# A delta-rule attention and mixture-of-experts kernel: the state product ahead of the first level of the triangular inverse

### What is the reference?

```python
def step(Sst, inp):
    q_t, k_t, v_t, a_t, b_t = inp
    Sst = Sst * a_t[..., None, None]
    kv = jnp.einsum('bhd,bhde->bhe', k_t, Sst)
    delta = (v_t - kv) * b_t[..., None]
    Sst = Sst + jnp.einsum('bhd,bhe->bhde', k_t, delta)
    o_t = jnp.einsum('bhd,bhde->bhe', q_t, Sst) * scale
    return (Sst, o_t)
...
o = rms_norm(o) * o_norm_w * jax.nn.silu(gate)
return o.reshape(b, s, H * DV) @ Wo
...
x = x + h
m = ln_scale * rms_norm(x)
y = jnp.square(jax.nn.relu(m @ W_fc)) @ W_proj
return x + y
...
logits = xf @ gate_W.T        # routing of the second layer
```

### What was edited?

In each step of the loop TensorE issues `state_k` before `level_t(L0)` and not behind it, and VectorE runs `state_in`, which evicts `state_k`, before its own `level_t(L0)`, which masks what TensorE's wrote. The instructions, their data and their banks are the same.

```diff
@@ -1753,8 +1753,8 @@   (VectorE)
 
             def step(t, p, more, ahead, tail):
                 f, q = t + 1, 1 - p
+                state_in(t, p)
                 level_t(t, L0)
-                state_in(t, p)
                 if more:
                     k_sum(f)
                 level_x(t, L0)
@@ -2035,9 +2035,9 @@   (TensorE)
 
             def step(t, p, more, ahead, tail):
 
+                state_k(t)
+                level_t(t, p, L0)
                 f, q = t + 1, 1 - p
-                level_t(t, p, L0)
-                state_k(t)
                 if more:
                     project(f, q, 3)
                 level_x(t, L0)
```

### What does the profiler show before the change?

How to read it: one execution, slowest core, us unless ns; L and a number is a source line. 1 busy time by engine, 2 the same in 40 slices (tenths; PEclk the granted TensorE clock), 3 DMA queues, 4 the chain that set the end, 5 groups by cost and what they waited for, 6 DMA issues and landing times.

```text
span 2590.6 us, 53221 instructions
## 1 busy us (share of the span) xinstructions
PE 2435.4 (94%) x16411; PEld 2210.1 (85%) x16411; DVE 1642.2 (63%) x3875; ACT 1124.7 (43%) x2351; POOL 914.4 (35%) x2106
## 2 busy tenths in 40 slices
PE   4599999999999999999999999877679999999998
PEld 4488899999999999999999999866569999999887
DVE  6456666666666666666666666447757666766554
ACT  2243344344344344434434434235555554555442
POOL 0134344344344344344344334200034434344432
PEclk9889999999999999999999999885689999999999
DMA  5301110110111111111111110269844545454430
GB/s 180 95 22 26 33 32 23 34 32 23 34 30 24 32 32 24 32 32 24 32 32 24 32 32 22 62 209 304 280 139 155 180 153 173 156 171 158 138 127 20
DMA packets 229961, 218.16 MB, mean 84 GB/s; under 512 B 130028, under 2 KB 204144, under 8 KB 220688
## 3 DMA queue, kind: packets, MB, share of 16 engines
q1 hardware_dynamic: 177360, 185.63, 22.8%
q0 software_dynamic: 11280, 29.31, 3.9%
q10 hardware_dynamic: 41264, 2.51, 1.0%
HBM read 164.65 MB, written 54.53 MB: 85 GB/s over the span
## 4 chain that ended last, share of the span: by engine, by line
PE 87%; DVE 6%; DMA 2%; issue 2%; ACT 1%; SPq 1%; ACTq 0%; POOL 0%; DVEq 0%; POOLq 0%
PE ps_front L765 13%; PE ps_back L1950 11%; PE ps_inva L765 8%; PE ps_invb L765 8%; PE ps_back L765 8%; PE ps_back L2011 5%; PE ps_inva L1916 4%; PE ps_back L1994 4%; PE ps_invb L1933 4%; PE ps_front L1896 4%; PE ps_back L2019 4%; PE ps_invb L1944 2%; PE ps_front L1889 2%; PE ps_invb L1935 1%; PE ps_inva L1918 1%
## 5 line engine op out<-in xcount | busy, mean ns | idle before, releaser
L628 DVE TENSOR_TENSOR w_lo<-w_raw,w_hi 128x512 fp32r<-128x512 f32 x288 | 189.6, 686 | 4.1 <-ACT w_hi L717 0.2
L765 PE MATMUL ps_back<-w_hi,eh_hi 128*128 128x256 f32 x624 | 180.0, 288 | 3.1 <-DVE eh_lo L638 3.1
L1224 POOL TENSOR_SCALAR xrow_v<-bag 128x1 f32<-128x1 f32 x31 | 7.0, 227 | 496.4 <-DVE bag L1741 496.4
L765 PE MATMUL ps_back<-w_lo,eh_hi 128*128 128x256 f32 x624 | 176.4, 283 | 0.0
L765 PE MATMUL ps_back<-w_hi,eh_lo 128*128 128x256 f32 x624 | 176.4, 283 | 0.0
L717 ACT ACTIVATE w_hi<-w_raw 128x512 fp32r<-128x512 f32 x288 | 169.6, 626 | 0.0
L1728 DVE TENSOR_TENSOR oT<-oT 128x512 f32<-128x512 f32 x64 | 44.3, 692 | 172.3 <-ACT oT L1385 172.3
L729 ACT ACTIVATE sact<-ps_inva 128x512 f32<-128x512 f32 (+1 forms) x96 | 49.6, 517 | 237.1 <-PE ps_inva L765 237.1
L1368 ACT ACTIVATE yi<-ps_invb 128x512 f32<-128x512 f32 x128 | 71.1, 623 | 183.6 <-PE ps_invb L1944 183.5
L765 PE MATMUL ps_inva<-xT_hi,w_hi 128*128 128x512 f32 (+1 forms) x384 | 135.4, 353 | 1.7 <-DVE xT_lo L633 1.7
L1598 DVE SCALAR_TENSOR_TENSOR aP<-ps_front,nbh,dT 128x256 f32<-128x256 f32 x256 | 111.1, 479 | 39.7 <-PE ps_front L1896 39.7
(11 more groups left out here) (392 smaller groups left out, 7195.4 us busy)
## 6 DMA issues: line engine op xcount, KB each, us to landing
w_raw<-wts_d SPq DMA_DIRECT2D x72, 1024.0 KB, 5.1
wts_d<-prep SPq DMA_DIRECT2D x96, 256.0 KB, 3.9
dT<-alphaT_d SPq DMA_DIRECT2D x32, 512.0 KB, 3.8
prep<-L_ffn_W_gate_dram SPq DMA_DIRECT2D x32, 256.0 KB, 3.3
prep<-L_ffn_W_up_dram SPq DMA_DIRECT2D x32, 256.0 KB, 3.8
prep<-L_ffn_W_down_dram SPq DMA_DIRECT2D x32, 256.0 KB, 4.8
x_all<-L_attn_x_dram SPq DMA_DIRECT2D x4, 1024.0 KB, 9.9
hTr<-hT_d SPq DMA_DIRECT2D x32, 128.0 KB, 2.0
```

Of the source, the lines that this page charges most:

```text
L628: V.tensor_tensor(piece(w_lo[p], m).bitcast(F32R), piece(w_raw, m), piece(w_hi[p], m), ALU.subtract).then_inc(split[n], 1)
L765: ins = MM(out_, w[a].bitcast(F32R), x[b].bitcast(F32R), start=start and n == 0, stop=stop and n == 2)
```

### How fast was the old version?

| | us |
|---|---|
| time, median of 3 runs | 2589.91 (2587.92 to 2592.32) |
| the profiled execution | 2592.32, span 2590.6 |
| TensorE busy | 2435.4 (94%) |
| VectorE busy | 1642.2 (63%) |
| ScalarE busy | 1124.7 (43%) |
| GpSimd busy | 914.4 (35%) |

### Did it help?

The edit cost 0.52% of the run time.

The changed kernel takes 2602.89 us (median, 2597.47 to 2603.93), the kernel before 2588.91 us (2582.78 to 2592.32) in the same comparison: ratio 1.0052, 95% interval 1.0029 to 1.0077. The change makes the kernel slower by about half a per cent: 14.0 us between the medians, 7.5 to 20 us by that interval. The time lies in the forecast range.

What follows compares the result with a forecast made beforehand. TensorE was taken as the limit in the loop's 31 steps; 30 uncovered returns of the logits bank at 0.53 us each add 15.9 us, giving 2606 us, range 2599 to 2613 (slower 0.91).

Steps and rivals of the forecast that it cites:

- the way logits -> VectorE's copy -> `state_k`: Loop steps: state_k must await VectorE's logits copy from ps_back0; level's products covered this before, nothing does after; 0.53 us.
- The price of one step: Per step: copy ends 916.89, return adds 0.06, state_k starts near 916.95 instead of 916.42: 0.53 us of empty TensorE.
- VectorE's swap harmless: VectorE, second order: state_in (2.16 us) first, masks end by about 921.3; level_x needs them near 922, so no second wait.
- 30 x 0.53 = 15.9 us: Copies before 1700 us, one ahead of each state_k from the third tile on: 30 bubbles of 0.53 us, 15.9 us.
- TensorE is the limit in all 31 steps: Loop over tiles: TensorE busy 800 of 800 us between 600 and 1400 us, without later idle time to recover the loss.
- The strongest way to the other side: Earlier state_in relieves a hidden wait, last steps' slack absorbs the bubble: time stays near 2591 us; no change 0.06.

### Why was the prediction right, and what its sum left out?

**The cause.** The forecast said that the first half of `state_k` writes the PSUM bank in which the routing logits of the tile before lie, and that the level's products, which used another bank, had been covering the way logits -> VectorE's copy -> `state_k`. That is what happened. The changed kernel took 2602.89 us against 2588.91 (ratio 1.0052), and the trace has one new wait, TensorE's for the logits copy: 29 times between 180 and 1640 us, 10.8 us in all, once in each step. With half of a projection, three matmuls, moved between the logits and `state_k`, the wait disappeared; the step took 49.29 us in the new order and 49.30 in the old with the same projection cut (kernels 2594.53 and 2595.76 us). From the first logits copy to the thirtieth these two took 1428.9 and 1428.1 us, where the changed kernel took 16.8 us more than the one before. So what costs is the uncovered return of one bank, and not the order of the products.

**The price of one step.** The forecast put 0.53 us on it: from where the next group had started (916.42) to the end of the copy plus 0.06 us. That path came out as forecast: `state_k` starts 0.88 us behind the logits products' start (921.30 to 922.18), forecast 0.89. But the step grew by more, from 48.96 to 49.56 us, 0.60 (0.58 in the median step). Behind the gap `state_k` takes 2.05 us instead of 1.84. The forecast had counted the run-out of the logits products in its 0.53, but not the slower start of the group behind the gap, and so this term of its sum was 0.05 to 0.07 short.

**The second half of the change.** The forecast called VectorE's swap harmless, because TensorE's `project` between the level's products and `level_x` leaves time for both. No second wait came, but the swap does more than no harm. With TensorE's half of the change alone the kernel took 2616.13 us (ratio 1.0112 to a kernel before of 2584.92 in that comparison), a step 49.93 us: VectorE then idles for the mask, does `state_in` late, and the transposes of `tail_o` start late and run longer. The swap on VectorE recovers 0.37 us in each step, 0.34 in the median step. Alone, against TensorE's old order, it cost 20 us (2605.40 us, ratio 1.0074), as the mask came 0.31 us too late for `level_x`.

**The count and the sum.** The forecast summed 30 x 0.53 = 15.9 us to 2606; the medians differ by 14.0, with 7.5 to 20 us open by the interval, so the whole kernel's time alone could not tell 0.53 from 0.60. That the sum came near is partly luck, as what it missed went both ways. From the first logits copy to the thirtieth the profiled executions took 1421.37 us (229.4 to 1650.77) and 1438.18 us (226.9 to 1665.08): +16.8 us for 29 returns, 0.58 each. The thirtieth return stands in the last step of the loop. There `level_x` waits for a DMA of the inverse's blocks anyway, and the chain of the kernel after goes past the logits, their copy and `state_k`:

```profile
1663.11 0.45 PE ps_back L2026 x2
...
1667.09 5.97 DMA y<-xy_d
1673.11 3.67 PE ps_invb L1933 x16
```

TensorE's wait for that load fell from 2.4 to 0.7 us, so the last return (0.26 us of waiting) hides in it. The step of the forecast that failed is therefore that TensorE is the limit in all 31 steps and pays for all 30 returns in full: true for 29, not for the last, where TensorE was no longer saturated in the kernel before either (of the 40 slices of its span the third to the 25th are at nine tenths or more, and the 26th, 1619 to 1684 us, at eight). Rightly read, the sum is 29 x 0.58 = 16.8.

The rest lies outside. The load of the blocks took 6.80 us before and 5.97 after, 0.83 less; but the products behind it (L1933) took 3.67 us for 2.98, with a granted clock of 0.50, its lower level, from 1665 to 1680 us, after TensorE had been busy for 1.99 of the 5 us from 1660 on; in the same step before it was 0.56 to 0.76 between 1650 and 1670. A later load of prepared weights on the chain took 6.36 us before and 4.62 after, 1.74 less. And the first logits copy came 2.5 us earlier, so that the kernel after was 14.3 us behind at the thirtieth, and the spans differ by 11.6. Those 2.5 us need not belong to the change: between 130 and 150 us the granted clock was 0.79 before and 0.88 after. With TensorE's half alone, which has the same order on TensorE, the first copy came at 228.8, and over all six traces it came between 222.1 us, with a granted clock of 1.00 in that stretch, and 229.4, with 0.79. One trace of each kernel does not settle it.

**The strongest way to the other side**, an earlier `state_in` that relieves a hidden wait, with the bubble lost in the slack of the last steps, did not come about: no wait of that kind was there before. The slack of the last step took in one return of 30, and the earlier `state_in` mends what TensorE's half would otherwise break (0.34 us in a step).

The Trainium skill, "PSUM — Partial Sum Buffer", section "PSUM bank collisions raise a hardware error", asks for semaphores by bank and quadrant and not by address. The logits take 8 columns of the bank and `state_k` writes all 512, so both overlap here in any case; no run tried to drop the wait.

### What carries over to other kernels?

When two groups on a saturated engine change places, write down for each the bank it takes and what last used that bank; a group that waits for nothing may be the cover of a round trip through another engine. One TensorE -> VectorE -> TensorE return of a bank, with only a tiny copy in it, cost 0.6 us each time, and three matmuls of other work (0.79 us) in between hid it. If one engine's list is reordered, reorder that of its consumer too: from the first logits copy to the thirtieth, TensorE's half alone cost 25.7 us, VectorE's half alone 16.9, both together 16.8 (whole kernels: 31, 20 and 14 us, the last in another comparison).

### What did the runs show of the hardware beyond that?

- A gap on TensorE costs more than its idle time. An empty stretch of 0.36 us, behind which the next group took 2.05 us instead of 1.84, lengthened the step by 0.60; a gap of 0.12 us before the transposes went with 0.22 us more for that group (1.09 against 0.87).
- Cover cuts both ways: moving half of a projection from ahead of the logits products to behind them covered one return and left less cover for another, ScalarE's copy of their operand. It cost 0.25 to 0.34 us in each step, 10 us in all (that this copy is the reason is read from the times, not tested).
